# Attention kernel in two layers: one PSUM bank for the row maxima, two for layer 1's transposes

**Profiler page.** How to read it: one execution, slowest core, us unless ns; L and a number is a source line. 1 busy time by engine, 2 the same in 40 slices (tenths; PEclk the granted TensorE clock), 3 DMA queues, 4 the chain that set the end, 5 groups by cost and what they waited for, 6 DMA issues and landing times.

```text
span 524.1 us, 8857 instructions
## 1 busy us (share of the span) xinstructions
PE 444.2 (85%) x2877; PEld 316.6 (60%) x2877; DVE 293.0 (56%) x568; ACT 289.6 (55%) x646; POOL 173.5 (33%) x347
## 2 busy tenths in 40 slices
PE   5479597799999899989998999899989887986654
PEld 1157476467767676767676766777677555644322
DVE  0534266845557655865576557655765576444341
ACT  2525544465568666765677566754764645365240
POOL 2266544134424442444235423540351012113020
PEclk9778998889999999999999999999999978977956
DMA  7960943633663356335534553346335755030011
GB/s 309 257 82 6 287 90 102 203 79 113 191 177 85 90 167 172 90 106 167 173 87 106 162 168 93 101 115 189 101 77 140 218 132 122 0 102 2 0 40 40
DMA packets 39796, 64.77 MB, mean 124 GB/s; under 512 B 5172, under 2 KB 22848, under 8 KB 39752
## 3 DMA queue, kind: packets, MB, share of 16 engines
q1 hardware_dynamic: 39752, 64.22, 43.9%
HBM read 43.10 MB, written 20.97 MB: 122 GB/s over the span
## 4 chain that ended last, share of the span: by engine, by line
PE 56%; issue 13%; DVE 13%; DMA 6%; SPq 5%; ACT 3%; POOL 2%; DVEq 0%; ACTq 0%; POOLq 0%
PE ps_b L835 13%; PE ps_a L835 12%; PE ps_o L919 10%; PE ps_max L891 4%; PE ps_logit L905 3%; PE ps_d L929 3%; DMA x_in<-in_x_dram 2%; DMA qk_stack<-heads_dram 2%; PE ps_d L950 2%; DVE e_lo L743 2%; PE ps_c L944 2%; DVE e L737 2%; DVE maxima L683 2%; SPq L261 2%; DVE x L753 1%
## 5 line engine op out<-in xcount | busy, mean ns | idle before, releaser
L683 DVE TENSOR_REDUCE maxima<-ps_max 128x2 f32<-128x512 f32 x128 | 88.3, 690 | 135.2 <-PE ps_max L891 134.8
L519 ACT ACTIVATE e<-ps_logit 128x512 f32<-128x512 f32 x128 | 76.3, 596 | 101.7 <-PE ps_logit L905 100.2
L406 POOL TENSOR_TENSOR o_lo<-o_n,o_hi 128x256 fp32r<-128x256 f32 x32 | 24.4, 763 | 167.1 <-ACT o_hi L533 167.1
L891 PEld LDWEIGHTS ps_max<-qk_stack 96*128 96x128 f32 x256 | 48.0, 193 | 23.2 <-issue 7.1
L891 PE MATMUL ps_max<-qk_stack 96*128 96x256 f32 x256 | 53.6, 291 | 9.8 <-DMA qk_stack<-heads_dram 9.8
L905 PE MATMUL ps_logit<-qk_stack 97*128 97x256 f32 x256 | 56.5, 303 | 1.9 <-ACT e L519 1.9
L835 PE MATMUL ps_a<-wqkv_hi,xn_hi 128*128 128x512 f32 x96 | 43.1, 448 | 8.8 <-issue 4.8
L418 POOL TENSOR_SCALAR e<-e,sum,cond_T 128x512 f32<-128x512 f32 x32 | 24.5, 767 | 63.3 <-DVE sum L749 63.3
L905 PEld LDWEIGHTS ps_logit<-qk_stack 97*128 97x128 f32 x256 | 40.6, 195 | 5.4 <-ACT e L519 3.2
L950 PE MATMUL ps_d<-ident_r,e 128*128 128x128 f32 x128 | 22.9, 307 | 23.5 <-DVE e_lo L743 23.5
L835 PE MATMUL ps_b<-wqkv_hi,xn_hi 128*128 128x512 f32 x96 | 41.6, 433 | 0.0
(11 more groups left out here) (139 smaller groups left out, 988.0 us busy)
## 6 DMA issues: line engine op xcount, KB each, us to landing
heads_dram<-heads_T SPq DMA_DIRECT2D x32, 512.0 KB, 4.1
qk_stack<-heads_dram SPq DMA_DIRECT2D x128, 128.0 KB, 4.0
qk_stack<-heads_dram SPq DMA_DIRECT2D x32, 256.0 KB, 3.5
x_in<-in_x_dram SPq DMA_DIRECT2D x8, 512.0 KB, 3.9
x<-in_x_dram SPq DMA_DIRECT2D x8, 512.0 KB, 3.6
out_dram<-x SPq DMA_DIRECT2D x8, 512.0 KB, 2.8
w_qkv_in<-in_L_cond_W_qkv_dram SPq DMA_DIRECT2D x4, 768.0 KB, 10.3
w_emb_in<-in_L_cond_W_emb_dram SPq DMA_DIRECT2D x4, 512.0 KB, 5.6
```

The source lines that it names most:

```text
L406: g_.tensor_tensor(o_lo[:, g], o_n[g % 2][:], f32(o_hi[:, g]), ALU.subtract).then_inc(g_olo, 1)
L519: a.activation(e[h % (2 * G)][:].rearrange("p t n -> p (t n)"), ps_logit[:], ACT.Exp).then_inc(a_e, 1)
L683: v.tensor_reduce(maxima[:, h // G, :, h % G], ps_max[h % 2][:].rearrange("p (t n) -> p t n", t=NT), AX.X, ALU.max).then_inc(v_max, 1)
L891: ins = mm(ps_max[h % 2][:, t * N:(t + 1) * N], q_stack[0:SHIFT_ROW, h, t * P:(t + 1) * P], k_stack[0:SHIFT_ROW, h, :], start=True, stop=True)
```

**Old kernel.**

- time, median of 3 runs (lowest to highest): 525.34 us (524.68 to 526.05)
- the profiled execution: its time, its span: 526.15 us, 524.1 us
- TensorE matmul busy (share of the span): 444.2 us (85%)
- VectorE busy: 293.0 us (56%)
- ScalarE busy: 289.6 us (55%)
- GpSimd busy: 173.5 us (33%)
- chain that ended last: TensorE, issue, VectorE, DMA: 56%, 13%, 13%, 6%

**Task.**

```python
# layer 0: b, n, dim = 8, 256, 512; 16 heads of depth 32
xn = _rms_norm(x, g_norm) * (1.0 + scale) + shift      # scale, shift from cond @ W_emb + b_emb
q, k, v = heads(xn @ W_qkv)
q, k = _rms_norm(q, g_q), _rms_norm(k, g_k)
attn = softmax(einsum('bhqd,bhkd->bhqk', q, k) * d ** (-0.5))
o = einsum('bhqk,bhkd->bhqd', attn, v)                 # back to b, n, dim
x = x + o + o @ W_out
# layer 1: the 256 tokens are its features, the 512 columns its sequence; cond is its mask
xt = transpose(x, (0, 2, 1))
q, k, v = xt @ Wq[1], xt @ Wk[1], xt @ Wv[1]
scores = einsum('bqd,bkd->bqk', q, k) / sqrt(16)
scores = scores * mask[:, None, :] + (1.0 - mask[:, None, :]) * -1e30
head = (softmax(scores, axis=2) * mask[:, :, None]) @ v
x = x + transpose(tile(head, (1, 1, 16)) @ Wo, (0, 2, 1))
```

**Change tried.**

`ps_max` becomes one bank instead of two, and the bank that comes free is `ps_e`. A head's product for the maxima now waits for the maximum of the head before it, where it waited for the one before that. In TensorE's slot the transposition of the maxima comes first and this product comes behind the logits and the values' product; in VectorE's slot the shift comes ahead of the row maximum. Layer 1's transposes go to `ps_d` for even blocks and to `ps_e` for odd ones.

```diff
-        ps_max = [bank(f"ps_max{k}") for k in range(2)]
+        ps_max = bank("ps_max")
         ps_o = bank("ps_o")
-        ps_a, ps_b, ps_c, ps_d = bank("ps_a"), bank("ps_b"), bank("ps_c"), bank("ps_d")
+        ps_a, ps_b, ps_c, ps_d, ps_e = bank("ps_a"), bank("ps_b"), bank("ps_c"), bank("ps_d"), bank("ps_e")
...
             def e1_hi_out(l, q):
-                a.activation(e1_hi[:, :, q * P:(q + 1) * P], ps_d[:].rearrange("p (t n) -> p t n", t=QT),
+                a.activation(e1_hi[:, :, q * P:(q + 1) * P], (ps_d, ps_e)[q % 2][:].rearrange("p (t n) -> p t n", t=QT),
...
             def e1_lo_out(l, q):
-                v.tensor_tensor(e1_lo[:, :, cols], ps_d[:].rearrange("p (t n) -> p t n", t=QT),
+                v.tensor_tensor(e1_lo[:, :, cols], (ps_d, ps_e)[q % 2][:].rearrange("p (t n) -> p t n", t=QT),
...
# VectorE's slot
+                for b, g in due(s, *SHIFT):
+                    shift_out(b, g)
                 for b, h in due(s, *MAX):
                     row_max(b, h)
-                for b, g in due(s, *SHIFT):
-                    shift_out(b, g)
...
             def max_logits(b, h):
-                wait(pe, v_max, at(b, H, h - 1))
-                if h % G == 1:
+                wait(pe, v_max, at(b, H, h))
+                if h % G == 0:
 
                     wait(pe, v_shift, at(b, NG, h // G))
...
             def e1_transposes(l, q):
-                ps = use("d", v_e1lo, at(l, 4, q + 1))
+                ps = use("de"[q % 2], v_e1lo, at(l, 4, q + 1))
...
# TensorE's slot
-                for b, h in due(s, *MAX):
-                    max_logits(b, h)
                 for b, g in due(s, *SHIFT):
                     max_T(b, g)
                 for b, h in due(s, *LOGITS):
                     logits(b, h)
                 for b, g in due(s, *PV):
                     weighted_v(b, g)
+                for b, h in due(s, *MAX):
+                    max_logits(b, h)
                 for l, q in due(s, *SCORE1):
                     scores1(l, q)
```

More of the change, by code:

```diff
@@ L682, in row_max @@
                 dve.wait_ge(p_max, at(b, H, h + 1))
-                v.tensor_reduce(maxima[:, h // G, :, h % G], ps_max[h % 2][:].rearrange("p (t n) -> p t n", t=NT),
+                v.tensor_reduce(maxima[:, h // G, :, h % G], ps_max[:].rearrange("p (t n) -> p t n", t=NT),
                                 AX.X, ALU.max).then_inc(v_max, 1)
@@ L688, in shift_out @@
                 wait(dve, s_shift[g], at(b, 32, 0))
-                v.tensor_scalar(shift_T[g][:], ps_max[1][0:NT * G, 0:P], -1.0, None, ALU.mult).then_inc(v_shift, 1)
+                v.tensor_scalar(shift_T[g][:], ps_max[0:NT * G, 0:P], -1.0, None, ALU.mult).then_inc(v_shift, 1)
             def o_norm(b, g):
@@ L815, in modulation_product @@
                 ins.then_inc(s_modT, 1)
-            freed = {"a": (s_condT_sb, 2), "b": (s_mod_b, 1), "c": (s_mod_rows, 2), "d": None}
-            banks = {"a": ps_a, "b": ps_b, "c": ps_c, "d": ps_d}
+            freed = {"a": (s_condT_sb, 2), "b": (s_mod_b, 1), "c": (s_mod_rows, 2), "d": None, "e": None}
+            banks = {"a": ps_a, "b": ps_b, "c": ps_c, "d": ps_d, "e": ps_e}
             def use(name, reader, value):
@@ L890, in max_logits @@
                 for t in range(NT):
-                    ins = mm(ps_max[h % 2][:, t * N:(t + 1) * N], q_stack[0:SHIFT_ROW, h, t * P:(t + 1) * P],
+                    ins = mm(ps_max[:, t * N:(t + 1) * N], q_stack[0:SHIFT_ROW, h, t * P:(t + 1) * P],
                              k_stack[0:SHIFT_ROW, h, :], start=True, stop=True)
@@ L896, in max_T @@
                 pe.wait_ge(v_max, at(b, H, G * (g + 1)))
-                tr(ps_max[1][0:NT * G, 0:P], maxima[:, g].rearrange("p t h -> p (t h)"), ident).then_inc(p_maxT, 1)
+                tr(ps_max[0:NT * G, 0:P], maxima[:, g].rearrange("p t h -> p (t h)"), ident).then_inc(p_maxT, 1)
             def logits(b, h):
```

**Forecast.** It took TensorE to bound the steady stretch, with the layer-1 transposes' wait for VectorE as largest single wait. A gain of 11 us in the batches, 14 us with the tail, gave 511.5 us, between 506 and 518 us.

**Outcome.** The kernel now needs 3.1% less time.

| | before | after |
|---|---|---|
| median (lowest to highest) | 525.01 us (523.8 to 526.05, 4 runs) | 508.15 us (507.57 to 510.95, 4 runs) |
| ratio, 95% interval | | 0.969 (0.9649 to 0.9732) |
| span of the profiled execution | 524.1 us | 506.1 us |
| TensorE busy | 444.2 us (85%) | 442.9 us (87%) |
| chain that ended last: TensorE, issue, VectorE | 56%, 13%, 13% | 71%, 7%, 11% |

What follows compares the result with a forecast made beforehand.

Steps and rivals of the forecast that it cites:

- the main cause: Layer-1 transposes in one bank wait 23.5 us for VectorE; a second bank removes 17.8 us in batches, 4.2 in the tail.
- the price of the new order: Batches: row maximum and the low half of k for the first score come 0.25 us later, costing 0.3 us.
- what is kept per batch: Seven batches: 2.54 us of transpose waits less 1.0 us of losses leaves about 1.5 us each, 11 us in all.
- the tail: Last batch, where nothing else runs: of 4.2 us of transpose waits removed, about 2.7 us should stay won.
- layer 0's output product: Batches: already waits 0.34 us for GpSimd's low part; shorter slots leave ScalarE behind, loss 0.5 us per batch.
- a transpose that waits for its normalisation: Batches: a last transpose waiting for its normalisation may cost 0.2 us.
- The next limit: Tail: normalisation on GpSimd, following VectorE's reciprocal, limits next, so about 2.7 of 4.2 us stay.
- One bank for the maxima costs little: Maxima's product: VectorE mostly waits for it (84 times, 134.8 us); a maximum takes 0.69 us of a 3.3 us slot.
- The other side that the prediction named: VectorE late in 44 of 128 heads, each costing TensorE 0.69 us: 30 us against 14 won, 541 us; slower 0.06.

**Why the prediction was right, and which of its steps were not.**

The forecast was 511.5 us, between 506 and 518, and faster; 508.15 us were measured. The direction and the main cause held. Three things did not: the price of the new order, what is kept per batch, and a gain ahead of layer 1 that the sum lacks. In the span, 6.1 us that were not forecast stand against 1.4 us too little in the batches and 0.4 us too little in the tail. Without them the time would have been about 514 us, still inside the range.

**The main cause: the second bank for layer 1's transposes.** With it, the next block's transposes no longer wait until VectorE has taken the last one out; that wait fell from 23.5 us to nothing. With the transposes of the changed kernel put back into one bank, and everything else left as changed, it took 537.82 us, 2.1% more than the kernel before in the same runs, where the changed kernel takes 3.1% less: 11.5 + 16.9 = 28.3 us (unrounded) hang on this bank under the new order. In a full batch it is worth 56.27 - 51.99 = 4.3 us. The trace with one bank shows three waits there, 1.42 + 1.38 + 1.38 = 4.18 us; with two banks they are gone, a new wait of 0.46 us takes back a part, and TensorE's busy time in the batch is 0.44 us shorter (50.24 and not 50.68). The Trainium skill says it in Perfetto Trace Analysis, "Optimizing Tensor Performance", Matmuls: independent groups should rotate through PSUM banks, so that one is taken out while the next is computed. The trace agrees: 4.3 us per batch.

**The new order was taken as nearly free, and it is not.** The prediction charged it with 0.3 us per batch, for the low half of k that layer 1's first score waits for and that then comes later. That wait grew by 0.21 us, as said, but layer 1's output product waits as well, 0.39 us. The score in a full batch of the kernel before:

```profile
266.88 0.47 PE L944 MATMUL ps_c<-k,q 96*128 96x512 f32 x1 [0.69 <-DVE k L722]
```

The output product and the score after the change:

```profile
252.01 0.66 PE L972 MATMUL ps_c<-head_T,wo 32*128 32x512 f32 x1 [0.39 <-issue]
...
257.99 0.47 PE L944 MATMUL ps_c<-k,q 96*128 96x512 f32 x1 [0.90 <-DVE k L722]
```

And with the new orders alone, in the kernel before, a batch takes 56.27 us and not 53.37, and the whole 540.16 us against 526.35. Since VectorE takes the row maximum at the head of its slot, a maximum that comes behind the values' product delays everything after it, among it the low part for which a single transpose bank waits: three waits per batch instead of two, 1.64 of the 2.9 us. In the changed kernel the third wait does not show, because the second bank takes away just the waits that the order adds to; what is left of the order's price is 0.21 + 0.39 = 0.60 us. So 2.54 us per batch was the right size of the wait in the kernel before, but not what the second bank is worth under the new order.

**What is kept per batch: predicted 1.5 us, measured 1.38 us in the three middle batches, by other losses.** The prediction put 0.5 us at layer 0's output product, which was to wait longer for GpSimd's low part, and 0.2 us at a transpose that waits for its normalisation. The first rests on a misread row: the 0.34 us are idle time ahead of a weight load, and the matmul behind it started only 0.1 us after the one before had ended. After the change that idle time is 0.21 us in the full batches, and neither wait of a matmul occurs there; they come only near the end (1.69 us for the low part in the seventh batch, 1.12 and 0.19 us for the normalisation in the sixth and seventh). In their place there are 0.46 us at the heads' transposes, which wait for VectorE, and the 0.39 us at layer 1's output product: 2.54 - 0.21 - 0.46 - 0.39 = 1.48 us. The last 0.1 us lies in the matmuls' own time (50.03 and then 50.24 us) and in a gap too short for the list. That the losses come to 1.16 us where 1.0 were forecast is luck, since the two largest of them were not in the forecast and the one that was largest there did not occur. All seven batches together gave 9.6 us where 11 were forecast.

**The tail was right.** From the first scores of the last batch to its values' product, 15.46 us became 12.60 us: 2.86 won where 2.7 were forecast. The next limit was the normalisation on GpSimd, as said (a wait of 1.59 us). Counted from the last projection 2.3 us remain, since the stretch before the scores got 0.6 us longer.

**One bank for the maxima costs little: right, but only in that place.** With the orders changed, one bank or two for the maxima gives the same time in full batches to 0.03 us. The other side that the prediction named, 541 us because TensorE waits a whole maximum in 44 heads, did not come: the product waited for a maximum three times, 2.2 us in all. With the second transpose bank kept and the maxima's product moved ahead of the values' product the kernel took 535.31 us, and ahead of the logits as well 542.84 us, because TensorE then stands still for the shift in nearly every fourth head (20.9 and 26.5 us in all). So it is the place behind the values' product that lets the gain of the second transpose bank be kept. The Trainium skill has the reason in PSUM — Partial Sum Buffer, "Engine vs sequencer instructions": matmuls start and complete in program order. The trace agrees: with the maxima's product directly ahead of the values' product, one of them waited 1.69 us, until 220.83 us, and the values' product behind it started only at 221.24 us.

**A term that was missing: the fill, 6.1 us.** The fill is the stretch before the first work of layer 1, and the prediction had no gain there. TensorE waited in it for rows that a DMA brings for the maxima, with logits and a values' product ready behind. The longest wait in mid-fill of the kernel before, and the values' product that followed it:

```profile
104.04 0.48 PE L891 MATMUL ps_max<-qk_stack 96*128 96x256 f32 x2 [3.21 <-DMA qk_stack<-heads_dram]
...
104.93 1.94 PE L919 MATMUL ps_o<-e,v_all 128*32 128x256 f32 x16
106.64 1.71 PE L919 MATMUL ps_o<-e,ones_col 128*32 128x256 f32 x16
```

The same values' product after the change, which now stands ahead of the product for the maxima; TensorE does not wait for the DMA there:

```profile
100.05 1.07 PE L919 MATMUL ps_o<-e,v_all 128*32 128x256 f32 x16
100.94 1.05 PE L919 MATMUL ps_o<-e,ones_col 128*32 128x256 f32 x16
```

It is the place of the product, and not a bank, that wins here. From the first product for the maxima to layer 1's first projection the kernel before took 85.4 us. The three kernels with that product behind the values' product took 79.4 us (as changed), 78.8 us (the new orders with the old banks) and 82.4 us (as changed, with one transpose bank); the two with the new banks but the product ahead of the values' product took 88.9 and 87.7 us, for there TensorE waits for the shift. The kernel before and the new orders with its banks differ in the order alone. How much the place wins is less sure. These are the stretches in the kernel before, after the change, with the new orders alone, and with one transpose bank (us, PE busy, PEld, DVE, ACT, POOL, PEclk, DMA share, GB/s; PEclk is TensorE's granted clock, 1.00 at the full 2.4 GHz):

```profile
62.90:148.30 85.40, 76.02 (x490) 58.33 (x491) 52.73 (x85) 43.83 (x100) 29.47 (x62) 0.92 0.51 139
```
```profile
62.80:142.20 79.40, 72.09 (x490) 55.83 (x490) 53.45 (x85) 44.17 (x101) 29.36 (x63) 0.98 0.56 154
```
```profile
62.00:140.80 78.80, 71.14 (x490) 55.66 (x490) 53.38 (x85) 44.19 (x101) 29.50 (x63) 0.98 0.56 155
```
```profile
59.50:142.00 82.50, 75.71 (x490) 57.92 (x490) 53.43 (x85) 44.31 (x101) 29.32 (x63) 0.92 0.56 148
```

TensorE's gaps fell from 9.38 us to 7.31, 7.66 and 6.79 us: about 2 us, in all three. After the change the other 4 us came from the same 490 matmuls, which took 72.09 us at a granted clock of 0.98 where they had taken 76.02 us at 0.92. With one transpose bank they took 75.71 us at 0.92, although the order was the new one. So about 2 us of the fill are the work of the place; the 4 us of the clock came in two of its three traces, and that they belong to it is not shown.

What stays open: the sixth batch lost 1.30 us and the seventh won 4.00 us. Their granted clocks also went opposite ways (0.88 to 0.81, and 0.81 to 0.89), but no run separated the clock from the order there.

**What to carry to other kernels.**

Before giving an engine a second bank, see which stage can do with one. In this kernel one bank was enough for the maxima as long as TensorE had other work (the values' product, 2 us) between the transposition of the maxima and the next product, longer than VectorE's delay with the shift; the place of the product in the slot decided that. Judge a bank and an order together: here the order alone cost 2.7%, the banks in another order cost 1.7 to 3.2%, and both together won 3.1%. And price a wait under the order in which the kernel will run, not under the old one.

**What was not expected of the hardware.**

A wait in the fill can be paid for twice, but not every time. In the kernel before TensorE was idle for 3.2 us up to 104.04 us; in the windows from 104.0 to 106.0 us and from 106.0 to 108.0 us its granted clock was 0.64 and 0.50, that is, in the second at 1.2 GHz, the lower of its two levels, and the values' product took 1.94 and 1.71 us where it takes 1.07 and 1.05 us at full clock. Two earlier waits in that fill, up to 79.76 and 90.83 us, were followed by a clock of 0.50 as well (82 to 84 us, 92 to 94 us). After the change the clock stayed at 1.00 from 68 to 142 us, though there was a wait of 0.92 us up to 86.46 us and one of 1.50 us up to 88.89 us. In the changed kernel with one transpose bank the same two waits (0.91 and 1.50 us, up to 84.26 and 86.71 us) went with a clock of 0.50 from 86 to 92 us. So the same idle time was followed by either level, and from one trace of each kernel it can't be told which a further execution would get.
